# Attention over gathered edges: a clear between the gathers on GpSimd, waits moved beside running gathers, and TensorE's selection of maxima placed between two quarters

**Profile.** The page is one execution under the profiler, slowest core; times in us unless marked ns, Lnnn a source line. Parts: engine busy times, 40 slices in busy tenths (PEclk is TensorE's granted clock), DMA queues, the critical chain, the costliest instruction groups (busy, mean ns, idle before and its releaser), DMA issues. The chain is left out here.

```text
span 4867.5 us, 71948 instructions
## 1 busy us (share of the span) xinstructions
PE 3735.0 (77%) x16919; PEld 2490.2 (51%) x16920; DVE 2191.3 (45%) x7743; ACT 1267.2 (26%) x2537; POOL 2843.7 (58%) x3564
## 2 busy tenths in 40 slices
PE   3976577777777797588888886899989967776767
PEld 1223355555555586465656553444444435554555
DVE  6977677777777635322222213333333222222222
ACT  3952222222222225323332221111101111121211
POOL 4000377777777402466666655777777746666665
PEclk9999777787777797599989998999999988888878
DMA  4431244444444204676666656777787754444443
GB/s 148 172 123 57 77 111 113 111 113 110 113 111 112 68 0 121 170 195 190 194 189 193 191 153 208 243 244 246 241 249 242 233 153 129 143 134 135 135 133 118
DMA packets 357400, 745.11 MB, mean 153 GB/s; under 512 B 80862, under 2 KB 165852, under 8 KB 353953
## 3 DMA queue, kind: packets, MB, share of 16 engines
q0 software_dynamic: 200560, 514.17, 37.3%
q10 hardware_dynamic: 86354, 132.02, 8.5%
q1 hardware_dynamic: 70364, 97.55, 6.1%
HBM read 649.67 MB, written 93.84 MB: 153 GB/s over the span
## 5 line engine op out<-in xcount | busy, mean ns | idle before, releaser
L816 POOL DMA_INDIRECT a_gathered<-table,record x850 | 809.1, 952 | 738.5 <-issue 690.3
L1712 POOL DMA_INDIRECT l_gathered<-table,record x850 | 810.5, 953 | 440.4 <-POOL stats L1716 305.1
L2129 POOL DMA_INDIRECT l_gathered<-table,record x782 | 752.0, 962 | 311.8 <-issue 260.2
L2318 PE MATMUL bank<-l_gathered,l_onehot 128*125 128x512 f32 x1564 | 718.4, 611 | 94.5 <-DMA l_gathered<-table,record 77.6
L1920 PE MATMUL bank<-l_gathered,l_onehot 128*125 128x256 f32 (+1 forms) x1275 | 438.1, 504 | 401.2 <-DMA l_gathered<-table,record 401.2
L1140 PE MATMUL bank<-a_gathered,a_onehot 128*125 128x264 f32 x1700 | 523.9, 468 | 76.1 <-DVE a_gathered L944 76.0
L1920 PEld LDWEIGHTS bank<-l_gathered,l_onehot 128*125 128x125 f32 x1275 | 300.7, 245 | 516.1 <-DMA l_gathered<-table,record 449.2
L2318 PEld LDWEIGHTS bank<-l_gathered,l_onehot 128*125 128x125 f32 x1564 | 293.4, 192 | 496.5 <-issue 346.9
L1825 ACT ACTIVATE l_part<-l_packed 128x1000 fp32r<-128x1000 bf16 (+1 forms) x300 | 314.0, 1071 | 837.9 <-PE bank L1901 733.2
L1140 PEld LDWEIGHTS bank<-a_gathered,a_onehot 128*125 128x125 f32 x1700 | 376.5, 230 | 172.9 <-DVE a_gathered L944 50.5
L1901 PE MATMUL bank<-rows_first,l_part 125*125 125x512 f32 x1250 | 308.3, 406 | 29.5 <-ACT l_part L1825 29.5
(11 more groups left out here) (276 smaller groups left out, 5542.5 us busy)
## 6 DMA issues: line engine op xcount, KB each, us to landing
l_packed<-adjacency ACTq DMA_DIRECT2D x201, 250.0 KB, 4.6
adjacency<-d_stage SPq DMA_DIRECT2D x25, 1562.5 KB, 5.3
l_packed<-adjacency ACTq DMA_DIRECT2D x100, 281.2 KB, 3.1
l_gathered<-table,record POOLq DMA_INDIRECT x1632, 4.6
a_gathered<-table,record POOLq DMA_INDIRECT x850
table<-rows_first POOLq DMA_DIRECT2D x50, 250.0 KB, 3.5
table<-l_work ACTq DMA_DIRECT2D x50, 250.0 KB
l_source_rows<-table ACTq DMA_DIRECT2D x50, 250.0 KB
```

The lines of the kernel that those rows point to most:

```text
L816: pool.indirect_dma_start(out=gathered0[s][:, j * TW:(j + 1) * TW], out_offset=None, in_=table0, in_offset=bass.IndirectOffsetOnAxis(ap=re ...
L1712: pool.indirect_dma_start(out=gathered[g][:, j, :], out_offset=None, in_=table, in_offset=bass.IndirectOffsetOnAxis(ap=record[k.t][:, j, 0 ...
L2129: pool.indirect_dma_start(out=gathered[:, j * w:(j + 1) * w], out_offset=None, in_=table, in_offset=bass.IndirectOffsetOnAxis(ap=record[t] ...
L2318: last = pe.matmul(total[0:NB, 0:w], onehot[t][:, j, :], rows[:, j, :], start=False, stop=(j == T - 1), skip_group_check=True)
```

**Timings so far.**

| | before |
|---|---|
| median of 3 runs | 4866.95 us (4859.53 to 4867.6) |
| profiled execution, its own time | 4869.13 us |
| its span in the trace | 4867.5 us |
| granted TensorE clock, mean | 0.868 |
| busy: TensorE, VectorE, ScalarE, GpSimd | 3735.0, 2191.3, 1267.2, 2843.7 us |
| gathers of the attention (L816) | 850, the first at 550.7 us, the last at 1650.7 us |

**Computes.**

```python
s = jnp.einsum('nhc,nhc->nh', Qh, Kh) / jnp.sqrt(jnp.float32(HEAD_DIM))   # 6250 x 8
src = jnp.concatenate([edge_index[0], loops])
dst = jnp.concatenate([edge_index[1], loops])
alpha = jax.nn.leaky_relu(s[src] + s[dst], NEG_SLOPE)
m = jax.ops.segment_max(alpha, dst, num_segments=N)
e = jnp.exp(alpha - m[dst])
denom = jax.ops.segment_sum(e, dst, num_segments=N)
a = e / denom[dst]
msg = Vh[src] * a[:, :, None]
attn = jax.ops.segment_sum(msg, dst, num_segments=N).reshape(N, D_MODEL)
...
```

**Modification.** GpSimd's gather of a block gets, after each of its first 16 indirect DMAs, a clear of a 128 x 256 float32 tile and a wait for it before the next indirect DMA. The wait for the next quarter, and the loading of the block's edge bounds, are put between the issue of a clear and the wait for it. Each block's bounds are loaded once instead of twice. On TensorE, the products that select the maxima of a block are put between the third and the fourth quarter's sums of the block before, and not after the fourth.

```diff
+            pause_done = sem("a_pause_done")
...
+            pause = phase.enter_context(nc.sbuf_tensor("a_pause", [P, 256], F32))
...
-                def gather(s, at):
+                def gather(s, beside=None):
+                    found = None
                     before = count_of(pool, rounds[s])
                     wait_apart(pool, record_loaded[s], before * 16 + 16, 16)
+                    wait_apart(pool, quarters_used[s], before * NQ + 1, 1)
                     for q, (j0, j1) in enumerate(QUARTERS):
-                        wait_apart(pool, quarters_used[s], before * NQ + q + 1, 1)
                         for j in range(j0, j1):
                             pool.indirect_dma_start(
                                 out=gathered0[s][:, j * TW:(j + 1) * TW], out_offset=None, in_=table0,
                                 in_offset=bass.IndirectOffsetOnAxis(ap=record[s][:, j, 0:1], axis=0),
                             ).then_inc(rows_gathered[s], 16)
+                            if j < T - 1:
+                                pool.memset(pause[:, :], 0.0).then_inc(pause_done, 1)
+                            if j == j1 - 1 and q < NQ - 1:
+                                wait_apart(pool, quarters_used[s], before * NQ + q + 2, 1)
+                            if j == QUARTERS[0][1] and beside is not None:
+                                found = beside()
+                            if j < T - 1:
+                                pool.wait_ge(pause_done, j + 1)
+                    pool.sem_clear(pause_done)
                     next_round(pool, rounds[s])
-
-                in_order_of_use(pool, gather)
+                    return found
+
+                def further(s, found):
+                    lo, hi = found
+                    with pool.If(hi > lo + RE):
+                        with pool.Fori(lo + RE, hi, RE):
+                            gather(s)
+
+                gather(0)
+                with pool.Fori(0, PAIRS - 1) as i:
+                    further(0, gather(1, lambda: edge_range(pool, 2 * i)))
+                    further(1, gather(0, lambda: edge_range(pool, 2 * i + 1)))
+                further(0, gather(1, lambda: edge_range(pool, BLOCKS - 2)))
+                further(1, edge_range(pool, BLOCKS - 1))
...
                     turn_carries(s, r)
                     if before is not None:
                         sums(before[0], before[1], 2)
+                    select_maxima(s, r)
+                    if before is not None:
                         sums(before[0], before[1], 3)
-                    select_maxima(s, r)
```

**Effect.** Slower: a run takes 6.7% more time than it did.

| | before | after |
|---|---|---|
| median (8 runs each) | 4867.28 us | 5192.69 us (5187.55 to 5198.4) |
| ratio, 95% interval | | 1.0671 [1.0659, 1.0683] |
| profiled span | 4867.5 us | 5194.1 us |
| first to last start of the attention's gathers | 1100.0 us | 1426.3 us |
| from the last gather's start to the end | 3216.8 us | 3216.2 us |

The change made the kernel 6.7% slower, by 325 us, and all of it lies between the first and the last gather of the attention: the first begins 1.0 us later than before, and what follows the last takes the same time.

What follows compares the result with a forecast made beforehand. GpSimd's gathers were taken to bound the attention: 16 periods of 1.53 us plus 1.25 make 25.7 us a block, 1287 us for 50 blocks against 1100, so 187 us more: 5054 us, range 5020 to 5095 us.

Steps and rivals of the forecast that it cites:

- GpSimd sets the pace: In the attention, 17 gathers at 1.25 us need 21.25 of 22.0 us a block; only 48 us waited for TensorE.
- The return of a buffer: Other limit in the attention: 20.4 us, about 2 to land and gathers of 25.7 make 24 us a block, not binding.
- The price of a plain clear: On GpSimd, a waited clear of 256 columns takes 0.32 us and makes the gather period 1.53 us instead of 1.25.
- The early waits for quarters keep themselves from showing: In GpSimd's gather loop, awaiting quarters early saves almost nothing and only keeps the new waits from showing.
- the sum: Per attention block 16 x 1.53 + 1.25 = 25.7 us; 50 blocks take 1287 us against 1100, 187 us more.
- All the old waits for TensorE vanish: The 48 us GpSimd waited for TensorE to release quarters, inside the old 1100 us, should vanish.
- almost nothing: Saving expected on GpSimd from loading the bounds once, as the old loop already kept a gap of 0.30 us.
- The earlier selection of the maxima saves nothing: On TensorE it shortens the buffer's return by one to two us, which no longer binds; saves only at the stage's end.
- the way to the other side: If buffers' return holds the attention and clears overlap the issue gap: up to 1 us a block saved, about 4820 us; faster 0.03.

**Why the prediction was right in direction and too small in size.**

Forecast: 5054 us, 187 us slower, with a range of 5020 to 5095 us. Measured: 5192.69 us, 325 us slower. The cause of the slowdown is that 16 waited clears a block were put between the indirect DMAs on GpSimd, the engine that already paced the attention. With the clears taken out and all else of the change left in, the kernel took 4865.23 us, the same as before (ratio 0.9994, 0.9985 to 1.0004).

- **GpSimd sets the pace: right.** Before, 17 gathers at 1.25 us filled 21.25 of 22.0 us a block; after, it waits for no other engine, and the 326 us appear in full between its first and last gather. The return of a buffer, forecast at 24 us a block, doesn't bind beside the 28.5 us that a block now takes.
- **The price of a plain clear: right in mechanism, slightly small.** I took it from the later stage, where clears of 300 columns were already waited for, and expected a period of 1.53 us. It is 1.55 us: gather 0.95, clear 0.325, gap 0.27. (The forecast's own terms, 0.95, 0.32 and 0.27, add up to 1.54.) Over 800 clears that is 240 us more than at 1.25 us a period, by far the largest part. The runs split these 0.30 us: a waited clear of 16 columns made the period 1.35 us, so the wait itself costs about 0.09 us, and another 0.20 us are what the longer clear adds. An unwaited clear of 16 columns left the period at 1.26 us, as it fits in the 0.30 us gap that was there anyway.
- **The early waits for quarters keep themselves from showing: wrong, and the main miss, 79 us.** The step "it only keeps the new waits from showing" took the written place of a wait for the place at which it runs.
- **A row that I had seen warned of it.** The later stage before the change has the same pair of waits at its quarters, and its timeline shows the longer gap, which I left out of the sum:

```profile
2412.95 0.94 POOL L1712 DMA_INDIRECT l_gathered<-table,record  x1 [0.27 <-POOL stats L1716]
2413.89 0.36 POOL L1716 MEMSET stats<- 128x300 f32 x1
2415.14 0.98 POOL L1712 DMA_INDIRECT l_gathered<-table,record  x1 [0.89 <-POOL stats L1716]
```

- **All the old waits for TensorE vanish: right, but not all of the extra time.** I let 48 us of waits go and gave the step from one block to the next its ideal 1.25 us. GpSimd no longer waits for TensorE, but that step, 1.93 us before, still takes 1.50 us. Of its 0.68 us above 1.25 only 0.43 us went, 21 us in all, and some 13 us of the sum's miss are the rest. With 1.55 for 1.53 us in 800 periods, 16 us, these are 29 us of the miss.
- **Not in the sum:** 10 us for the loading of the bounds, 11 us for a gap of 1.7 us behind the gather with index 10 in every sixth block, and some 9 us scattered over other places. 187 + 29 + 79 + 10 + 11 + 9 = 325. The bounds were put at "almost nothing" as well: their loads keep the sequencer for 1.19 us, and where they begin late the next gather starts 0.73 to 0.76 us after their end, with a period of 1.76 us. Where they began earlier, since the gather beside them didn't wait for the clear, it was 1.56 us. What makes the gap behind gather 10 stays open; no load of instructions is in the trace there. It costs 12 to 13 us in the other kernels with waited clears as well, and not there without clears or with unwaited small ones.
- **The earlier selection of the maxima saves nothing: right.** Alone on the kernel before it gave a ratio of 0.9991 (0.9981 to 1.0001). But the way to the other side that I named, up to 1 us a block by this step where the buffers' return holds, is not there either: the stage went from 1100.0 to 1096.9 us, which is 0.06 us a block.

Two statements of the Trainium skill bear on what was seen. Its page "Perfetto Trace Analysis", section "GPSIMD Engine Instruction", has an instruction of GpSimd pushed into a wait queue, after which the sequencer can fetch the next; its section "Sequencer-only Instruction (DRAIN, etc)" has the sequencer itself wait. The trace agrees in the gaps: 0.27 us behind the clear where the wait travels with the gather, 0.80 us where a lone wait for the clear stands ahead of it. That the sequencer goes on while a gather still waits is not seen here: the row that resets the clears' semaphore, written behind a block's last gather, comes 0.04 us after the end of the clear for which that gather waits, in all 50 blocks.

**What to carry to other kernels.**

Before an instruction is put on the engine that sets the pace, read the gap that is already between its instructions: work that fits in it and is waited for by nobody is free (a clear of 0.12 us in a gap of 0.30 us), and what exceeds it is paid at every repetition (0.19 us for a clear of 0.325 us that nobody waits for). Where an instruction needs two waits, see in the sequencer's rows which of them becomes an instruction of its own, and keep the one that ends last from being it, for example by putting the other wait on another instruction: here that was worth 84 us of 5193. And when a price is taken from another stage that already does the same, take all of its gaps, those at the borders of a group too, and not the commonest alone.

**What the runs showed of the hardware that I had not expected.**

- Waiting for the clear ahead of it costs a gather little by itself: the gap behind the clear is 0.27 us waited for, 0.16 to 0.18 us not. Where that wait stands as an instruction of its own ahead of the gather, it adds 0.53 us, whether the clear is 0.125 or 0.325 us long.
- A clear that nobody waits for starts at the very end of the gather before it and takes up the gap between gathers: the period is 1.26 us with 16 columns and 1.44 us with 256, against 1.25 us with none.
- TensorE had less to do in a given time after the change and ran at a lower clock: in 200 us of the stage (1050 to 1250 us) it was busy for 122.3 us at a mean granted clock of 0.74 of the full 2.4 GHz, against 145.5 us at 0.77 before. So the share of the stage at the lower level, 1.2 GHz, grew. The gathers' pace didn't hang on it: GpSimd waited for TensorE nowhere in the stage.
